# Expert results added by indirect transfers into a DRAM copy of the residual, and one DRAM copy at the end

## The edit

The scatters of phase B go into `sum_d`, a DRAM copy of `x1` with 512 pad rows behind it, as accumulating transfers. SyncE writes `x1` into it during phase A. Both results of a token now go to one row, so GpSimd has to keep apart the tiles of different experts: a table `after`, computed between the phases, gives for each tile how many completions of each `yw` buffer belong to tiles of earlier experts, and GpSimd loads two numbers of it for each tile and waits for them. Within one expert no wait is added. For the tiles behind the last one in use, the table gives all earlier tiles. Pad rows are no longer skipped, but added into the pad rows of `sum_d`. The stage of loads, adds and stores is replaced by four DRAM to DRAM copies of a quarter of the output each. The constant 1 is taken from `b2` instead of from `x1`.

```diff
-        y_d = nc.dram_tensor("y_d", [PAIRS, D], F32).ap()
+        sum_d = nc.dram_tensor("sum_d", [B * N + TP, D], F32).ap()
@@ sync
+            def store_x1(g):
+                sp.wait_ge(s_x1, g + 1)
+                sp.dma_start(sv[:, of(g), :], x1[:, of(g), :]).then_inc(s_x1_out, 16)
...
-            def load_y(c, q):
-                sp.dma_start(y_in(q), yv[:, bass.ds(c * CB, CB), :]).then_inc(s_y_in[q], 16)
-            def store(c):
-                sp.wait_ge(s_c_sum, c + 1)
-                v = bass.ds(c * CB, CB)
-                sp.dma_start(ov[:, v, :], x1[:, v, :]).then_inc(s_stored, 16)
...
+            ov = out.rearrange("b n d -> (b n) d")
+            for c in range(4):
+                v = slice(c * (B * N // 4), (c + 1) * (B * N // 4))
+                sp.dma_start(ov[v, :], sum_d[v, :]).then_inc(s_stored, 16)
@@ gpsimd
+            pool.wait_ge(s_x1_out, 16 * NG)
+            pool.wait_ge(s_tab, 1)
             def slot_b(s, k):
                 if tile(s) and not (isinstance(s, int) and s < 0):
+                    done = [pool.value_load(after[0:1, bass.ds(s + q * NT, 1)], min_val=16 * TC, max_val=16 * TC * NT)
+                            for q in range(YB) if since(s, q + 1)]
+                    for q, n in enumerate(done):
+                        pool.wait_ge(s_y_out[q], n)
                     pool.wait_ge(s_yw, s + 1)
                     pool.nop(nofuse=True)
                     for c in range(TC):
                         pool.indirect_dma_start(
-                            y_d[:, :],
-                            bass.IndirectOffsetOnAxis(ap=y_idx[:, k, c:c + 1], axis=0),
-                            yw[:, k % YB, c, :], None, bounds_check=PAIRS - 1,
-                            oob_is_err=False).then_inc(s_y_out[k % YB], 16)
+                            sum_d[:, :], bass.IndirectOffsetOnAxis(ap=y_idx[:, k, c:c + 1], axis=0),
+                            yw[:, k % YB, c, :], None, compute_op=ALU.add).then_inc(s_y_out[k % YB], 16)
@@ vector
-            c = Chain(dve, s_tab_chain, 0, 33)
+            c = Chain(dve, s_tab_chain, 0, 45)
...
+                c(dve.scalar_tensor_tensor(before[:, :], past[:, :], til[:, e - 1:e], before[:, :], ALU.mult, ALU.add))
+            c(dve.scalar_tensor_tensor(past[:, :], tile_no[:, :], t0[:, E:E + 1], tile_no[:, :], ALU.is_ge, ALU.mult))
+            c(dve.tensor_tensor(before[:, :], before[:, :], past[:, :], ALU.max))
+            for q in range(YB):
+                v = slice(q * NT, (q + 1) * NT)
+                dve.tensor_scalar(half[:, :], before[:, :], 1.0 - q, None, ALU.add).then_inc(s_half, 1)
...
+                c(dve.tensor_scalar(after[:, v], half[0:1, :], 16.0 * TC, 16.0 * TC, ALU.mult, ALU.max))
...
-            with dve.Fori(0, B // CB // 2) as i:
-                for q in range(2):
-                    v = bass.ds(i * 2 * CB + q * CB, CB)
-                    dve.wait_ge(s_y_in[q], i * 16 + 16)
-                    dve.tensor_tensor(x1[:, v, :], x1[:, v, :], y_in(q)[:, :, 0:D], ALU.add).then_inc(s_c_half, 1)
-                    dve.wait_ge(s_c_half, i * 2 + (q + 1))
-                    dve.scalar_tensor_tensor(x1[:, v, :], x1[:, v, :], -1.0, y_in(q)[:, :, D:2 * D],
-                                             ALU.add, ALU.add).then_inc(s_c_sum, 1)
```

More of the change, by code:

```diff
@@ L76, in program @@
         ids = sb("ids", [128, B], I32)
-        pad = sb("pad", [128, ROW], I32)
+        pad = sb("pad", [128, TC, ROW], I32)
         tile_no = sb("tile_no", [128, NT])
@@ L149, in program @@
         pos = sb("pos", [128, 2, BLK])
-        meta = sb("meta", [128, BLK, META])
+        meta_i = sb("meta", [128, BLK, META], I32)
+        meta = meta_i[:, :, :].bitcast(F32)
         row_out = sb("row_out", [128, 4, GB, ROW], I32)
@@ L162, in program @@
         tabs = sb("tabs", [1, 2 * NT + E], I32)
+        before = sb("before", [128, NT])
+        half = sb("half", [128, NT], I32)
+        after = sb("after", [1, YB * NT], I32)
         row_in = sb("row_in", [128, RB, TC, ROW], I32)
@@ L166, in program @@
         yw = sb("yw", [128, YB, TC, D])
-        is_first = sb("is_first", [128, TC])
         w_sel = sb("w_sel", [128, RB, TC])
@@ L249, in program @@
         s_yw = sem("s_yw")
-        s_c_half = sem("s_c_half")
-        s_c_sum = sem("s_c_sum")
+        s_x1_out = sem("s_x1_out")
+        s_half = sem("s_half")
         s_stored = sem("s_stored")
@@ L255, in program @@
         s_y_out = [sem(f"s_y_out{n}") for n in range(YB)]
-        s_y_in = [sem(f"s_y_in{n}") for n in range(2)]
         def since(n, first):
@@ L345, in hid_l @@
             return part_of(2 * q + 1)
-        def y_in(q):
-            return (w1h, w1l)[q][:, :].bitcast(F32).rearrange("p (b d) -> p b d", b=CB)
         block = ctx.enter_context(nc.Block())
@@ L389, in _ @@
                     load_x(2 if n == 5 else 3)
-            sp.wait_ge(s_b2_parts, 2)
+            sp.wait_ge(s_b2_parts, 3)
             sp.dma_start(b2_hl[0:1, :], b2_h[:, :]).then_inc(s_b2_moved, 16)
@@ L395, in _ @@
                 load_x(i)
+            sv = sum_d[0:B * N, :].rearrange("(b n) d -> n b d", n=N)
+            def store_x1(g):
+                sp.wait_ge(s_x1, g + 1)
+                sp.dma_start(sv[:, of(g), :], x1[:, of(g), :]).then_inc(s_x1_out, 16)
+            for g in range(4):
+                store_x1(g)
+            with sp.Fori(4, NG) as g:
+                store_x1(g)
             sp.wait_ge(s_tab, 1)
-            no_pair = pad[:, :].rearrange("p (c r) -> p c r", c=1).to_broadcast([128, TP // 128, ROW])
             for e in range(E):
@@ L402, in _ @@
                 sp.dma_start(rows_d[bass.ds(n_e + e * CAP, TP), :].rearrange("(c p) r -> p c r", p=128),
-                             no_pair).then_inc(s_pads, 16)
+                             pad[:, :, :]).then_inc(s_pads, 16)
             sp.dma_start(rows_d[E * CAP:E * CAP + TP, :].rearrange("(c p) r -> p c r", p=128),
-                         no_pair).then_inc(s_pads, 16)
+                         pad[:, :, :]).then_inc(s_pads, 16)
             sp.wait_ge(s_pads, 16 * (E + 1))
@@ L418, in reload_rows @@
             def reload_rows(i, k):
-                sp.wait_ge(s_sel, i * (3 * RB) + 3 * (k - RB + 1))
+                sp.wait_ge(s_sel, i * (2 * RB) + 2 * (k - RB + 1))
                 load_rows(i * RB + k, k)
@@ L431, in _ @@
                 sp.wait_ge(s_y_out[q], 16 * TC * ((NT - q + YB - 1) // YB))
-            yv = y_d.rearrange("(b n k) d -> n b (k d)", n=N, k=2)
-            ov = out.rearrange("b n d -> n b d")
-            def load_y(c, q):
-                sp.dma_start(y_in(q), yv[:, bass.ds(c * CB, CB), :]).then_inc(s_y_in[q], 16)
-            def store(c):
-                sp.wait_ge(s_c_sum, c + 1)
-                v = bass.ds(c * CB, CB)
-                sp.dma_start(ov[:, v, :], x1[:, v, :]).then_inc(s_stored, 16)
-            for q in range(2):
[L444 to L451, removed]
+            ov = out.rearrange("b n d -> (b n) d")
+            for c in range(4):
+                v = slice(c * (B * N // 4), (c + 1) * (B * N // 4))
+                sp.dma_start(ov[v, :], sum_d[v, :]).then_inc(s_stored, 16)
+            sp.wait_ge(s_stored, 16 * 4)
         @block.gpsimd
@@ L458, in _ @@
                 pool.memset(t[:, :], v).then_inc(s_const, 1)
[L459 to L462, removed]
+            pool.memset(pad[:, :, 0:D], 0).then_inc(s_const, 1)
+            pool.iota(pad[:, :, D], pattern=[[128, TC]], base=B * N, channel_multiplier=1).then_inc(s_const, 1)
+            pool.memset(pad[:, :, D + 1:ROW], 0).then_inc(s_const, 1)
+            pool.iota(ids[:, :], pattern=[[N, B]], base=0, channel_multiplier=1).then_inc(s_const, 1)
             pool.iota(iota_i[:, 0:E], pattern=[[-1, E]], base=E, channel_multiplier=0).then_inc(s_const, 1)
@@ L599, in slot_b @@
                     act.wait_ge(s_down_ps, t + 1)
-                    act.wait_ge(s_sel, 3 * t + 3)
+                    act.wait_ge(s_sel, 2 * t + 2)
                     r = k % YB
@@ L633, in _ @@
             dve.wait_ge(s_veps_set, 1)
-            dve.tensor_scalar(b2_h[:, :], b2_f[:, :], WS, None, ALU.mult).then_inc(s_b2_parts, 1)
+            dve.tensor_scalar(b2_f[:, :], b2_f[:, :], 1.0, WS, ALU.subtract, ALU.mult).then_inc(s_b2_parts, 1)
             dve.wait_ge(s_b2_parts, 1)
-            dve.scalar_tensor_tensor(b2_l[:, :], b2_f[:, :], WS, b2_h[:, :], ALU.mult, ALU.subtract).then_inc(s_b2_parts, 1)
+            dve.tensor_copy(b2_h[:, :], b2_f[:, :]).then_inc(s_b2_parts, 1)
+            dve.wait_ge(s_b2_parts, 2)
+            dve.tensor_tensor(b2_l[:, :], b2_f[:, :], b2_h[:, :], ALU.subtract).then_inc(s_b2_parts, 1)
             dve.wait_ge(s_cols_T, 1)
@@ L707, in places @@
                 c.step(dve.tensor_scalar(den[:, :], egap[:, :], 1.0, None, ALU.add))
-                dve.tensor_copy(meta[:, :, 0], ids[:, ids_of])
+                dve.tensor_copy(meta_i[:, :, 0], ids[:, ids_of])
                 c.wait()
@@ L724, in row_ends @@
```

(13 more changed lines are left out.)

## The program it belongs to

```python
def reference(x, adj, W, a, Wr, br, ln_g, ln_b, W1, b1, W2, b2):
    x = x + gnn(layernorm(x), adj, W, a)          # x1, shape (128, 128, 128)
    x = x + ffn(layernorm(x), Wr, br, ln_g, ln_b, W1, b1, W2, b2)
    return x

def ffn(...):                                     # xt: (16384, 128)
    probs = softmax(xt @ Wr + br)
    top_p, top_idx = top_k(probs, 2)
    weights = top_p / top_p.sum(-1)
    h = gelu(einsum(xn * ln_g[e] + ln_b[e], W1[e]) + b1[e])   # 128 -> 512
    y = einsum(h, W2[e]) + b2[e]                              # 512 -> 128
    return (weights[:, :, None] * y[top_idx]).sum(1)
```

## The kernel as it stood

| what | us |
|---|---|
| median of three runs | 1017.2 |
| lowest, highest run | 1014.16, 1018.99 |
| the profiled execution: span of its trace (no time of its own beside it is listed) | 1015.5 |
| PE busy | 728.2 |
| VectorE busy | 690.3 |
| GpSimd (POOL) busy | 606.4 |
| ScalarE busy | 575.4 |
| `y_d` scatters on GpSimd: 284 of them, busy together | 348.5 |
| `rows_d` scatters on GpSimd: 256 of them, busy together | 255.6 |

### Its profile

How to read it: one execution, slowest core, us unless ns; L and a number is a source line. 1 busy time by engine, 2 the same in 40 slices (tenths; PEclk the granted TensorE clock), 3 DMA queues, 4 the chain that set the end, 5 groups by cost and what they waited for, 6 DMA issues and landing times.

```text
span 1015.5 us, 24224 instructions
## 1 busy us (share of the span) xinstructions
PE 728.2 (72%) x6610; PEld 545.1 (54%) x6611; DVE 690.3 (68%) x2380; ACT 575.4 (57%) x1371; POOL 606.4 (60%) x560
## 2 busy tenths in 40 slices
PE   2777667777776764104999999999999999990000
PEld 2666556566665653102766666777766666660000
DVE  4599888889888976612776666777777666661444
ACT  1698757676667643003777777776677777750000
POOL 0000667676767667771788787778878878783000
PEclk9899878788879775556999999999999999995555
DMA  3224411111111111153332222332223222214998
GB/s 110 84 74 135 147 45 55 40 55 43 55 41 54 43 48 52 51 151 76 83 89 76 79 84 85 78 91 80 84 77 87 79 81 79 84 44 129 290 308 267
DMA packets 115453, 94.23 MB, mean 93 GB/s; under 512 B 11653, under 2 KB 106172, under 8 KB 115400
## 3 DMA queue, kind: packets, MB, share of 16 engines
q1 hardware_dynamic: 98120, 59.55, 21.7%
q0 software_dynamic: 17280, 34.13, 9.4%
HBM read 48.72 MB, written 46.74 MB: 94 GB/s over the span
## 4 chain that ended last, share of the span: by engine, by line
POOL 26%; issue 22%; DMA 6%; DVE 2%; PE 1%; POOLq 1%; SPq 0%; ACT 0%; DVEq 0%; ACTq 0%
POOL y_d L490 22%; DMA w1l<-y_d 6%; POOL rows_d L480 4%; DVE x L949 1%; DVE x L951 1%; POOLq L490 1%; SPq L441 0%; PE ps L1104 0%; DMA row_in<-rows_d 0%; PE ps L1087 0%; DMA rows_d<-row_out,idx 0%; PE ps L1088 0%; PE ps L1089 0%; DMA y_d<-yw,y_idx 0%; PE ps L1075 0%
## 5 line engine op out<-in xcount | busy, mean ns | idle before, releaser
L490 POOL DMA_INDIRECT y_d<-yw,y_idx x284 | 348.5, 1227 | 113.9 <-issue 91.7
L480 POOL DMA_INDIRECT rows_d<-row_out,idx x256 | 255.6, 998 | 203.8 <-DVE idx L730 103.7
L939 DVE CAST arena<-arena 128x1024 f16<-128x1024 f32 x142 | 99.4, 700 | 125.3 <-ACT arena L594 125.3
L594 ACT ACTIVATE arena<-ps,b1c 128x512 f32<-128x512 f32 x284 | 176.4, 718 | 3.5 <-PE ps L1089 3.2
L941 DVE TENSOR_TENSOR arena<-arena 128x1024 f16<-128x1024 f32 x142 | 174.0, 1225 | 4.9
L1104 PE MATMUL ps<-w2h,arena 128*128 x2272 | 174.1, 220 | 0.0
L605 ACT ACTIVATE yw<-ps,w_sel 128x128 f32<-128x128 f32 x284 | 80.9, 368 | 131.1 <-PE ps L1104 111.0
L1104 PEld LDWEIGHTS ps<-w2h,arena 128*128 128x128 f16 x2272 | 136.0, 98 | 16.1 <-issue 16.1
L969 PE MATMUL ps<-ident,arena 128*128 128x128 f32 x384 | 72.3, 322 | 75.9 <-ACT arena L551 36.9
L1104 PE MATMUL ps<-w2l,arena 128*128 x1136 | 109.9, 220 | 0.0
L1087 PE MATMUL ps<-rT,w1h 128*128 128x512 f16 x284 | 108.7, 383 | 1.5 <-ACT arena L594 1.2
(11 more groups left out here) (174 smaller groups left out, 1204.5 us busy)
## 6 DMA issues: line engine op xcount, KB each, us to landing
row_in<-rows_d SPq DMA_DIRECT2D x71, 264.0 KB, 3.0
x<-in_x_dram SPq DMA_DIRECT2D x16, 512.0 KB
w1h<-y_d SPq DMA_DIRECT2D x8, 1024.0 KB, 6.6
w1l<-y_d SPq DMA_DIRECT2D x8, 1024.0 KB, 7.0
out_dram<-x SPq DMA_DIRECT2D x16, 512.0 KB, 3.9
y_d<-yw,y_idx POOLq DMA_INDIRECT x284
w_stage<-in_L_ffn_W_dram SPq DMA_DIRECT2D x16, 256.0 KB, 2.8
rows_d<-row_out,idx POOLq DMA_INDIRECT x256, 2.3
```

Source lines behind the costliest of these rows:

```text
L480: pool.indirect_dma_start(rows_d[:, :], bass.IndirectOffsetOnAxis(ap=idx[:, (k + 3) % 4, n:n + 1], axis=0), row_out[:, (k + 3) % 4, n % GB ...
L490: pool.indirect_dma_start(y_d[:, :], bass.IndirectOffsetOnAxis(ap=y_idx[:, k, c:c + 1], axis=0), yw[:, k % YB, c, :], None, bounds_check=P ...
L594: last = act.activation(hid(q)[:, c, :], ps_up[:, c, :], ACT.Gelu, bias=b1c[:, bass.ds(e * HC + c, 1)], scale=1.0 / WS)
L939: dve.tensor_copy(hid_h(q)[:, v, :], hid(q)[:, v, :]).then_inc(s_hid_hi, 1)
```

## Measured

The edit cost 11.4% of the run time.

The changed kernel takes 1133.1 us in the median (1129.2 to 1134.4), the kernel before 1016.2 us: the ratio is 1.114, with a 95% interval of 1.110 to 1.118. The profiled execution has a span of 1131.0 us, 115.5 us more than before.

A forecast was written before the change was run, and what follows sets the result against it. GpSimd and TensorE were taken to bound phase B together, and transfers the last stage. 1017 - 57 + 21 + 16 + 7 = 1004 us, a little hidden in TensorE's limit, so 1000 us, range 965 to 1060 us.

The forecast's parts named there:

- GpSimd and TensorE bound phase B together: Phase B: GpSimd needs 6.1 us a tile for scatters; TensorE, busy 420 of 440 us, needs about as much.
- What comes: two register loads and two waits a tile on GpSimd.: Phase B, on GpSimd: added costs of 21 us for register loads, 16 us at expert changes, 7 us for pad tiles.
- the strongest way to the other side: Phase B scatters: accumulating issue costs GpSimd 0.5 us more each, 142 us, ending near 1140 us; slower by over 0.5%: 0.32.
- The likeliest case: Whole kernel: 1000 us, with chance 0.60 for faster by over 0.5%.
- the upper bound of 1060 us: Whole kernel: the slow end of the predicted range of 965 to 1060 us.
- The gain at the end: Last stage: a copy of 8.4 MB taking 34 us with start and landing replaces 91 us, gaining about 57 us.
- The register loads: Phase B, on GpSimd: two loads a tile, 0.3 us for both, an estimate, 71 x 0.3 = 21 us.
- The waits between experts: Phase B, on GpSimd: waits for scatters to land at seven changes of expert, 2.3 us each, 16 us in all.
- three tiles of pads: Phase B's trailing tiles that hold only pads: GpSimd waits there as at expert changes, 7 us.
- The size of one wait: GpSimd at an expert change: 2.3 us from scatter start to landing with the addition, estimated from 2.1 us.

## Looking back

### Why the prediction of 1000 us was wrong

**The main cause.** An accumulating scatter holds GpSimd longer than a plain one, and GpSimd had no slack left in phase B: before the change, too, its scatters followed each other with the usual 0.30 us between them. Undisturbed it takes 1.55 us instead of 0.98, and in the mean over 284 scatters 1.795 instead of 1.227 us: 161 us more on an engine without slack, against 60 us gained at the end. Two runs show it from both sides. The changed kernel with the addition alone taken out of its scatters took 957.0 us, 5.6% less than the kernel before. The kernel before with the addition put on its scatters, and stores of the residual in phase A to add to, took 1170.0 us, 15.2% more.

**That GpSimd and TensorE bound phase B together: right.** The prediction had 6.1 us a tile for GpSimd and TensorE busy in 420 of 440 us. Between 500 and 900 us of the kernel before TensorE was in fact busy for 399.75 of 400 us, and ScalarE waited for it (111.0 us) and hardly for scatters (10.7 us), so TensorE was no less the limit than GpSimd. After the change a tile takes about 8.6 us, all of it GpSimd's, and TensorE's share of a 400 us stretch fell to 81%.

**The step that failed: "What comes: two register loads and two waits a tile on GpSimd."** This list of additions priced the new kind of transfer at its landing only, and left its issue at the old mean of 1.227 us. The missing term is 284 x 0.568 = 161 us. The prediction named a costlier issue as the strongest way to the other side, with 0.5 us a scatter and a time near 1140 us, and that is what happened, at 0.57 us and 1133 us. That the time comes so close is partly luck: the 161 us are 19 us more than the 142 reckoned there, and the 21 us for register loads, which that time also held, did not come. Nothing in the profile before held a scatter with an addition, so no row spoke for the old price either, and 284 times any error in it falls on the limiting engine. The likeliest case and the upper bound of 1060 us both took it as settled.

**The gain at the end: right.** Expected were 57 us, measured are 60.0 us from the start of the last scatter to the end. The rate of the old last stage carried over to the DRAM to DRAM copy: 277 GB/s before, 282 after, each over its whole stretch.

**The register loads: too high.** Expected were 21 us. In the changed kernel GpSimd's idle time ahead of a tile's first scatter is the same 0.30 us as between any two, so the loads cost nothing that the trace shows there. Whether they lengthen the gaps at the changes of expert, the trace does not tell.

**The waits between experts: right in sum, not in their places, and in size by luck.** Expected were seven waits of 2.3 us and three tiles of pads with 7 us, 23 us in all. The trace shows ten gaps with 24.3 us beyond the usual 0.30: seven changes of expert, one tile of pads and not three, and two at the start of phase B. The last two come from the table's smallest value, 64 completions for each buffer (the `max` with `16 * TC`), which makes tile 1 wait for tile 0 and tile 2 for tile 1, though one expert owns them (the first change of expert comes at 571.75 us). In the changed kernel all of it is on the path, as GpSimd has no slack; the 4.8 us of gaps before the change go off it. With the addition taken out the gaps came to 21.4 us and phase B grew by 5 us only, as the scatters were 10.8 us shorter in sum than before.

The size of one wait, 2.3 us, was reckoned as the whole time from a scatter's start to its landing, though 0.98 us of that was said to be GpSimd's own, which would leave 1.3 us. The wait ahead of the last tile measures 2.55 - 0.30 = 2.25 us. An accumulating scatter lands later than was taken: SyncE, which waits for the last one, starts the copies 3.3 us after its start (1102.77 - 1099.45), and with plain scatters in the same kernel 2.2 us after it:

```profile
922.85 0.96 POOL L491 DMA_INDIRECT sum_d<-yw,y_idx  x1 [0.30 <-issue]
925.09 2.52 SPq L444 DMA_DIRECT2D out_dram<-sum_d  x4
```

On GpSimd 4.1 us pass from the start of the scatter waited for to that of the next (1089.78 to 1093.88). What fills the 0.8 us beyond SyncE's 3.3 stays open.

**What of a scatter is longer.** Not the bytes: accumulating scatters of half the width took the same 1.55 us. Not mainly the rows: with 64 rows instead of 128 the addition still cost an undisturbed scatter 0.50 us of its 0.59, and the kernel took 1086.8 us (958.7 us with plain scatters of 64 rows). In the mean over all scatters it cost 0.446 us of 0.606, so there the rows had a larger part. It isn't a wait for earlier transfers either, since the first scatter of phase B, after 22.2 us of idle time, took 1.61 us, as the timeline of the changed kernel has it:

```profile
480.92 1.61 POOL L491 DMA_INDIRECT sum_d<-yw,y_idx  x1 [22.20 <-ACT yw L604]
```

What the queue shows is that an accumulating scatter is cut finer. These are the queue of GpSimd's transfers in the page of the changed kernel, and the same with the addition taken out:

```profile
q0 software_dynamic: 49088, 35.95, 22.6%
```

```profile
q0 software_dynamic: 17280, 35.95, 11.2%
```

The same 35.95 MB go in 49,088 packets instead of 17,280. The 256 scatters of phase A have 32 packets each in all these kernels if the plain ones of phase B do (540 x 32 = 17,280), which leaves (49,088 - 8,192) / 284 = 144 packets for an accumulating scatter of 128 rows. With 64 rows the queue held 30,912, or 80 for each, the rows and 16 more both times. But the issue time of accumulating scatters follows this number only weakly, 0.15 us for 64 packets. At that slope the 112 packets more than a plain scatter has would be 0.26 us, an estimate, so the greater part of the 0.59 us would be a fixed piece of work at each transfer. What that work is stays open. The Trainium skill, page "DMA: Bandwidth & Descriptors", section "SWDGE vs HWDGE vs iDMA", says that the descriptors of transfers issued from GpSimd are computed in software on GpSimd's own cores. The trace agrees in that GpSimd itself is busy for the longer time. The DMA engines are no limit, at a share of 0.46 in phase B.

### What to carry to other kernels

A transfer has two prices, the time to move the data and the time that the issuing engine needs for it, and a new kind of transfer can change the second. Before putting `compute_op` on scatters, see what binds the stage: if it is GpSimd's issuing, multiply the extra by the number of transfers, here 0.57 us x 284, and measure that number on one small kernel before trusting the rest of the sum. And the gain was there: a final pass that only adds and stores can be made three times as short by having the sum ready in DRAM, if the accumulation isn't paid for on the limiting engine.

### What the runs showed of the hardware

An accumulating indirect scatter of 128 rows of 512 bytes holds GpSimd for 1.55 us undisturbed, a plain one for 0.96 to 0.98 us; with 64 rows they take 1.40 and 0.90 us. Half the rows saved only 0.15 and 0.06 us, so for a given number of rows transfers of 128 cost GpSimd less than twice as many of 64, in both kinds.

VectorE's work beside them costs about the same in both kinds. The means lie 0.25 us above the undisturbed times (1.227 against 0.98 us before, 1.795 against 1.55 after), and the long ones, up to 2.30 us, are those that overlap VectorE's casts and subtractions. The Trainium skill, page "SBUF — State Buffer", section "SBUF: two separate sides", says that GpSimd and VectorE share a pair of SBUF ports, that an operation of VectorE in a 2-port perf mode holds it for the whole instruction, and that GpSimd cannot write descriptors meanwhile. The overlap in the timeline agrees, and so does the end of phase B in the kernel before: the 11 scatters that start after VectorE's last subtraction (909.88 us) take 0.98 us each. No run here took VectorE's work away, and which of its operations run in such a mode no trace shows.

Four DRAM to DRAM copies of 2.1 MB each were done 28.2 us after the first was issued (1102.77 to 1131.0), which is 297 GB/s together; the row of 30 us with 282 GB/s begins before them.

The granted clock of TensorE fell from 1.00 to 0.91 between 500 and 900 us. The timeline of the changed kernel shows one such stretch, TensorE's 512-column matmuls after a wait:

```profile
696.43 0.62 PE L1076 MATMUL ps<-ident,row_in 128*128 128x128 f16 x8 [0.27 <-ACT rT L583]
698.84 0.61 PE L1088 MATMUL ps<-rT,w1h 128*128 128x512 f16 x1 [1.79 <-ACT arena L593]
699.24 0.63 PE L1089 MATMUL ps<-rT,w1h 128*128 128x512 f16 x1
699.67 0.63 PE L1090 MATMUL ps<-rT,w1l 128*128 128x512 f16 x1
```

After 1.79 us of idle time they start about 0.43 us apart, at the lower of the two levels (1.2 GHz; the granted clock was 0.61 in the mean from 698 to 702 us), and from 702.48 us on 0.21 us apart, at 2.4 GHz (1.00 from 702.3 to 706 us). The mean of these matmuls went from 383 to 451 ns. It comes with the waits that GpSimd's longer scatters bring. I read it as an effect and not as a cause of the time, since GpSimd has no gap in which it waits for TensorE's results; no run separates the two.
